# Layer norm of two token blocks ahead of attention, of two in pieces between exps; x laid out by blocks

**Trace summary.** How to read it: one execution, slowest core, us unless ns; L and a number is a source line. 1 busy time by engine, 2 the same in 40 slices (tenths; PEclk the granted TensorE clock), 3 DMA queues, 4 the chain that set the end, 5 groups by cost and what they waited for, 6 DMA issues and landing times.

```text
span 849.9 us, 13976 instructions; the slowest of 8 cores (847.0 to 849.9 us)
## 1 busy us (share of the span) xinstructions
PE 820.3 (97%) x4704; PEld 380.7 (45%) x4704; DVE 318.0 (37%) x400; ACT 332.2 (39%) x388; POOL 101.4 (12%) x152
## 2 busy tenths in 40 slices
PE   7689999999999999999999999999999999999998
PEld 3234334545555545444444444444444444444443
DVE  2455455644675655853111222222111221112222
ACT  1357889998998996332111110000111111110000
POOL 8000001220330232022000000000301000000000
PEclk9799999999999999999999999999999999999999
DMA  8999933000000003068412221000843131001223
GB/s 119 158 168 205 216 115 100 3 1 2 2 2 2 2 2 50 1 87 126 62 26 50 33 43 25 1 1 0 119 80 51 25 50 26 1 1 49 100 109 138
DMA packets 25760, 49.92 MB, mean 59 GB/s; under 512 B 1760, under 2 KB 5856, under 8 KB 25696
## 3 DMA queue, kind: packets, MB, share of 16 engines
q0 software_dynamic: 17264, 32.25, 24.8%
q1 hardware_dynamic: 8432, 16.78, 5.9%
HBM read 72.88 MB, written 8.39 MB: 96 GB/s over the span
## 4 chain that ended last, share of the span: by engine, by line
PE 93%; DMA 2%; issue 1%; DVE 1%; ACT 1%; POOL 1%; DVEq 0%; ACTq 0%; POOLq 0%
PE pm L657 20%; PE pu L358 14%; PE ps L596 13%; PE ps L601 13%; PE ps L334 8%; PE pu L601 7%; PE pu L596 6%; PE pm L397 4%; PE pm L386 2%; DMA xr<-wq 2%; PE pm L321 1%; PE pm L244 1%; PE pm L291 1%; PE pm L407 1%; PE pm L427 1%
## 5 line engine op out<-in xcount | busy, mean ns | idle before, releaser
L686 ACT ACTIVATE att<-ps 128x1024 bf16<-128x1024 f32 x256 | 250.1, 1028 | 46.0 <-PE ps L334 42.6
L657 PE MATMUL pm<-hid,att 128*128 128x512 bf16 x768 | 166.1, 379 | 2.3 <-DVE hid L917 2.3
L358 PE MATMUL pu<-att,kvt 64*128 64x512 bf16 x1024 | 156.3, 376 | 0.0
L713 ACT ACTIVATE kva<-ps 128x512 bf16<-128x512 f32 x64 | 38.0, 596 | 247.2 <-PE ps L596 247.2
L334 PE MATMUL ps<-att,kva 64*128 64x512 bf16 x512 | 108.6, 380 | 9.9 <-ACT att L686 2.7
L657 PEld LDWEIGHTS pm<-hid,att 128*128 128x128 bf16 x768 | 75.0, 98 | 93.3 <-issue 3.2
L917 DVE SCALAR_TENSOR_TENSOR hid<-ps,kva 128x512 bf16<-128x512 f32 x64 | 44.1, 691 | 159.1 <-PE ps L601 159.1
L951 DVE TENSOR_TENSOR xr<-pm,xr 128x512 f32<-128x512 f32 x64 | 44.3, 692 | 124.1 <-PE pm L657 124.1
L358 PEld LDWEIGHTS pu<-att,kvt 64*128 64x128 bf16 x1024 | 59.4, 93 | 45.6 <-issue 26.4
L334 PEld LDWEIGHTS ps<-att,kva 64*128 64x128 bf16 x512 | 31.6, 93 | 65.1 <-issue 50.1
L596 PE MATMUL ps<-xh,wat 128*128 128x512 bf16 x256 | 60.5, 379 | 0.0
(11 more groups left out here) (105 smaller groups left out, 691.9 us busy)
## 6 DMA issues: line engine op xcount, KB each, us to landing
xr<-x SPq DMA_DIRECT2D x4, 2048.0 KB, 18.6
out<-xr SPq DMA_DIRECT2D x7, 1024.0 KB, 4.4
att<-wd POOLq DMA_DIRECT2D x24, 256.0 KB, 12.3
xh<-x POOLq DMA_DIRECT2D x4, 1024.0 KB, 25.6
xr<-wq POOLq DMA_DIRECT2D x8, 512.0 KB, 41.1
hid<-wo POOLq DMA_DIRECT2D x8, 512.0 KB, 67.1
wgu<-wg POOLq DMA_DIRECT2D x12, 256.0 KB, 4.6
wgu<-wu POOLq DMA_DIRECT2D x12, 256.0 KB, 5.4
```

The costliest lines, as they stand in the source:

```text
L358: m = e.matmul((UA, UB)[hd], kvt[ROWS[r], kc * 192 + hd * 64:kc * 192 + hd * 64 + 128], PT[s % NP][ROWS[r], hd * 512:(hd + 1) * 512], star ...
L657: m = e.matmul((M0, M1)[i % 2], WD[:, c * 1024 + o * 128:c * 1024 + (o + 1) * 128], hid_at(c, tb), start=(c == 0), stop=(c == NHALF - 1))
L686: e.activation(PT[s % NP], PS[s % 2], AF.Exp, scale=SC_ATTN).then_inc(a_exp, 1)
L713: e.activation(SILU[n % 4], GU[n % 3][0], AF.Silu, scale=INV127).then_inc(a_silu, 1)
```

**Timings so far.**

| what | before |
|---|---|
| time, median of 3 runs | 851.88 us (851.31 to 852.55) |
| time of the profiled execution | 851.4 us |
| its span on the slowest core | 849.9 us |
| TensorE (PE) busy | 820.3 us, 97% |
| ScalarE (ACT) busy | 332.2 us, 39% |
| VectorE (DVE) busy | 318.0 us, 37% |
| loads through the GpSimd queue | 32.25 MB as written |
| first pair of query weights (`wq`) landed | 23.1 us after the start |
| mean granted TensorE clock, 8 cores | 0.994 to 1.000 |

**Computes.**

```python
x = x + attn(layernorm(x))     # x: 2048 tokens x 1024 per core
x = x + ffn(layernorm(x))      # layernorm: (x - mean) / sqrt(var + 1e-5)

def attn(x):                   # 8 heads of 256, keys and values through a latent of 64
    q = x @ Wq.T;  kv = x @ Wkv_down.T
    k = kv @ Wk_up.T;  v = kv @ Wv_up.T
    return softmax(q @ k.T / 16) @ v @ Wo.T

def ffn(x):                    # hidden 3072, int weights scaled by 1/127
    return (silu(x @ wg.T) * (x @ wu.T)) @ wd.T
```

**Change tried.** The tensor x comes in a layout by blocks, so that each partition reads 16 KB in one piece for a block instead of eight pieces of 2 KB. The queue order was x0, `wkv`, `wku`, two of `wq`, x1, x2, x3; it becomes x0, `wkv` (half its size, no duplicate columns), x1, a quarter of `wku`, two of `wq`, x2, x3, the rest. Blocks 0 and 1 are normed ahead of step 0, block 1 in PSUM tiles of its own. The mean, the mean of squares and the latent of block 2 are issued as halves of four chunks after single steps; those of block 3 partly. The latent, formerly one product with duplicated columns, is two products per chunk of 64 columns each. The folded query weights are copied as two halves. Warm-up products go from 40 to 28, with six more between the first products of block 0. At the start of each set of down products TensorE waits for the hidden chunk of its own block instead of all four; the last down product, its addition and its store go in two halves of 256 tokens.

```diff
-N_WARM = 40
+N_WARM = 28
+SQ_ACT = (1024, 2048, 0, 1024)
...
-    x_d = nc.dram_tensor("x", [D, T], F32, kind="ExternalInput").ap()
+    x_d = nc.dram_tensor("x", [NTB, 128, NCH * 512], F32, kind="ExternalInput").ap()
-    wkv_d = nc.dram_tensor("wkv", [128, 1024], F32, kind="ExternalInput").ap()
+    wkv_d = nc.dram_tensor("wkv", [128, 512], F32, kind="ExternalInput").ap()
...
+    MEAN1 = [M0, PS[1][:, 0:512], M0, M1]
+    MSQ1 = [M1, PS[1][:, 512:1024], M1, M0]
+    KEYS1 = [UA, UA, M0, M1]
+    TURN1 = [UB, UB, M0, M1]
...
-            e.memset(att[:, 0:1024], 0.0).then_inc(g_zero, 1)
-            for tb in range(NTB):
-                e.dma_start(out=xh[:, tb * 4096:(tb + 1) * 4096].rearrange("p (c n) -> p c n", c=NCH),
-                            in_=x_v[:, :, tb * 512:(tb + 1) * 512]).then_inc(d_xb[tb], 16)
-                if tb == 0:
-                    e.memset(avg, 1.0 / 1024.0).then_inc(g_init, 1)
-                    e.memset(ident, 0.0).then_inc(g_init, 1)
-                    e.dma_start(out=WKV, in_=wkv_d).then_inc(d_wkv, 16)
-                    e.dma_start(out=WKU, in_=wku_d).then_inc(d_wku, 16)
-                    e.dma_start(out=WQ[0], in_=wq_d[0]).then_inc(d_wq[0], 16)
-                    e.dma_start(out=WQ[1], in_=wq_d[1]).then_inc(d_wq[0], 16)
+            e.memset(PT[NP - 1], 0.0).then_inc(g_zero, 1)
+            def load_x(tb):
+                e.dma_start(out=xh[:, tb * 4096:(tb + 1) * 4096], in_=x_d[tb]).then_inc(d_xb[tb], 16)
+            load_x(0)
+            e.memset(avg, 1.0 / 1024.0).then_inc(g_init, 1)
+            e.dma_start(out=WKV, in_=wkv_d).then_inc(d_wkv, 16)
+            load_x(1)
+            e.dma_start(out=WKU[:, 0:256], in_=wku_d[:, 0:256]).then_inc(d_wku, 16)
+            e.dma_start(out=WQ[0], in_=wq_d[0]).then_inc(d_wq[0], 16)
+            e.dma_start(out=WQ[1], in_=wq_d[1]).then_inc(d_wq[0], 16)
+            e.memset(kvt.rearrange("p (k c) -> p k c", c=192)[:, :, 64:128], 1.0).then_inc(g_init, 1)
+            load_x(2)
+            load_x(3)
+            e.dma_start(out=WKU[:, 256:1024], in_=wku_d[:, 256:1024]).then_inc(d_wku_rest, 16)
             for p in range(1, NPAIR):
...
+            for part in (0, 1):
+                e.wait_ge(v_down, 2 * NCH * NTB + part)
+                at = (NTB - 1) * 512 + part * 256
+                e.dma_start(out=out_d[o * 128:(o + 1) * 128, at:at + 256],
+                            in_=xr_at(o, NTB - 1)[:, part * 256:part * 256 + 256]).then_inc(d_out, 16)
...
+            def mean(n, M, lo=0, hi=NCH):
+                for c in range(lo, hi):
                     m = e.matmul(M, avg, xh_at(c, n % NTB), start=(c == 0), stop=(c == NCH - 1))
-                m.then_inc(p_mean, 1)
+                if hi == NCH:
+                    m.then_inc(p_mean, 1)
...
-            def kv(tb):
+            def kv(tb, lo=0, hi=NCH):
                 e.wait_ge(d_wkv, 16)
-                if tb > 0:
+                if tb == 1:
+                    e.wait_ge(v_kv, 1)
+                if tb >= 2:
                     e.wait_ge(a_msq, tb + 1)
-                for c in range(NCH):
-                    m = e.matmul(UA if tb == 0 else M0, WKV[:, c * 128:(c + 1) * 128], xh_at(c, tb),
-                                 start=(c == 0), stop=(c == NCH - 1))
-                m.then_inc(p_kv, 1)
+                    e.wait_ge(v_mb, tb + 1)
+                M = KEYS1[tb]
+                for c in range(lo, hi):
+                    for half in (slice(0, 64), slice(64, 128)):
+                        m = e.matmul(M[half, :], WKV[:, c * 64:(c + 1) * 64], xh_at(c, tb),
+                                     start=(c == 0), stop=(c == NCH - 1))
+                if hi == NCH:
+                    m.then_inc(p_kv, 1)
...
-                e.wait_ge(d_wku, 16)
+                e.wait_ge(d_wku if p == 0 else d_wku_rest, 16)
-                m.then_inc(p_wat, 1)
+                    if c % 4 == 3:
+                        m.then_inc(p_wat, 1)
...
-            for i in range(N_WARM):
-                e.matmul(PS[0][:, 0:512], att[:, 0:128], att[:, 0:512], start=True, stop=True)
+            keep_busy(N_WARM)
             first_mean(0)
+            keep_busy(2)
             first_mean_sq(0)
+            keep_busy(4)
             kv(0)
             kv_turn(0)
+            first_mean(1)
+            first_mean_sq(1)
             e.wait_ge(v_var, 1)
             e.wait_ge(a_msq, 1)
+            e.wait_ge(v_mb, 1)
             fold_q(0)
-            queries(0, M1)
+            kv(1)
+            queries(0, PS[0][:, 0:512])
+            kv_turn(1)
             for h in range(NKC):
-                if h in (4, 8, 12):
-                    kv(h // 4)
-                    kv_turn(h // 4)
+                if h == 1:
+                    e.wait_ge(v_var, 2)
+                    e.wait_ge(v_mb, 2)
+                    e.wait_ge(a_msq, 2)
+                if h == 8:
+                    e.wait_ge(v_var, 3)
+                    first_mean(3)
+                    kv_turn(2)
+                if h == 12:
+                    kv(3)
+                    kv_turn(3)
                 attend(0, h)
-                if h in (1, 5, 9):
-                    first_mean(h // 4 + 1)
-                if h in (3, 7, 11):
-                    first_mean_sq(h // 4 + 1)
+                if h in (1, 2):
+                    e.wait_ge(v_wat, 2)
+                    first_mean(2, 4 * h - 4, 4 * h)
+                if h in (3, 4):
+                    first_mean_sq(2, 4 * h - 12, 4 * h - 8)
+                if h in (6, 7):
+                    kv(2, 4 * h - 24, 4 * h - 20)
+                if h in (9, 10):
+                    e.wait_ge(v_kvt, 3)
                 if h == 13:
                     e.wait_ge(v_kvt, NTB)
                     e.wait_ge(v_var, NTB)
                     fold_q(1)
...
+            def last_down(o, tb):
+                for part in (0, 1):
+                    if part == 1:
+                        e.wait_ge(v_down, 2 * NCH * NTB - 1)
+                    for c in range(NHALF):
+                        m = e.matmul((M1, M0)[part][:, 0:256], WD[:, c * 1024 + o * 128:c * 1024 + (o + 1) * 128],
+                                     hid_at(c, tb)[:, part * 256:part * 256 + 256],
+                                     start=(c == 0), stop=(c == NHALF - 1))
+                    m.then_inc(p_down, 1)
...
-                        e.wait_ge(v_h, FFN_HALF * (half + 1))
                         e.wait_ge(v_var, 2 * NTB)
+                    if i < NTB:
+                        e.wait_ge(v_h, FFN_HALF * (half + 1) - NTB + 1 + tb)
+                    if n == 2 * NCH * NTB - 1:
+                        last_down(o, tb)
+                        continue
...
-            square(0)
-            square_mean(0)
-            rstd(0)
-            for tb in range(NTB):
-                for kc in range(4):
-                    expo(4 * tb + kc)
-                    if tb + 1 < NTB and kc == 1:
-                        square(tb + 1)
-                    if tb + 1 < NTB and kc == 2:
-                        square_mean(tb + 1)
-                if tb + 1 < NTB:
-                    rstd(tb + 1)
+            for tb in (0, 1):
+                square(tb)
+                square_mean(tb)
+                rstd(tb)
+            for s in range(NKC):
+                expo(s)
+                if s == 3:
+                    square_mean(2)
+                if s == 6:
+                    rstd(2)
+                if s == 7:
+                    square(3)
+                if s == 8:
+                    square_mean(3)
+                if s == 11:
+                    rstd(3)
...
-                e.wait_ge(p_wat, p + 1)
-                e.tensor_copy(wat[:, p * 1024:(p + 1) * 1024], PM).then_inc(v_wat, 1)
+                for half in (0, 1):
+                    e.wait_ge(p_wat, 2 * p + half + 1)
+                    e.tensor_copy(wat[:, p * 1024 + half * 512:p * 1024 + half * 512 + 512],
+                                  (M0, M1)[half]).then_inc(v_wat, 1)
...
-            for tb in range(NTB):
-                square(tb)
-                first_chain(tb)
-                kv(tb)
-                kv_turn(tb)
-                if tb == 0:
-                    fold_q(0)
-                    queries(0, M1)
+            square(0)
+            first_chain(0)
+            kv(0)
+            kv_turn(0)
+            square(1)
+            first_chain(1)
+            fold_q(0)
+            kv(1)
+            queries(0, PS[0][:, 0:512])
+            kv_turn(1)
+            square(2)
+            first_chain(2)
+            kv(2)
+            square(3)
+            kv_turn(2)
+            first_chain(3)
+            kv(3)
+            kv_turn(3)
...
+                    if half == 1 and i == NCH * NTB - 1:
+                        last = xr_at(o, tb)
+                        e.tensor_add(last[:, 0:256], M1[:, 0:256], last[:, 0:256]).then_inc(v_down, 1)
+                        e.wait_ge(p_down, 2 * NCH * NTB + 1)
```

(144 more changed lines are left out.)

4 lines of the change are left out of this document (1 added, 3 removed).

**Predicted.** TensorE with waits for small VectorE and ScalarE steps was taken to bound attention's start. 9 us there plus 2 and 0.35 in the FFN made 11.4: 840.5 us, or 846 at 3 in 10, hence 841.5, between 837 and 847.

**After the run.** The edit saved 1.2% of the run time.

The changed kernel takes 841.38 us (median of 4 runs, 840.76 to 842.16) against 851.74 us before (median of 4, 851.31 to 852.55): a ratio of 0.9878, 95% interval 0.9861 to 0.9895, or 10.4 us less.

The account below looks back on a forecast made before the run.

Parts of the forecast that it names:

- attention's start: First scores of attention: forecast at 31 to 33 us, against 30.75 us before.
- the first unit: Attention's crowded stretch, 31 to 75 us: 10 us less forecast, before subtracting 1 us for attention starting later.
- the FFN's ends: FFN: 2 of 2.3 us of waits on the last hidden chunk go, and halving the last addition saves 0.35 us.
- a microsecond charged for a chance that did not come true: Latent: 840.5 us raised to 841.5 for a 3 in 10 chance that its 64-column products run singly.
- Block 1 ahead of attention: Block 1's mean, mean of squares and latent, about 6 us, leave attention's stretch for the wait where TensorE idles.
- The later start: Ahead of attention: x1 before the query weights adds about 0.7 MB, or 4 us at 173 GB/s; 1 us charged.
- the giving back: Loads ahead of attention: contiguous rows of x return two or three of the 4 us of delay.
- Idle time and half clock: Attention's stretch: 3 us off 7.1 us of TensorE idle time, and 1 to 2 us for passes at half clock.
- The 64-column halves: Latent products: halves run in pairs, 840.5 us; one after the other, 1.9 us more for each of three blocks, 846 us; 3 in 10.
- The way the prediction named: Slower case, about 853 us: query weights 4.4 us late, latent halves singly (5.7 us), idle time unchanged; slower given 0.04.

**Why the prediction was right in its sum, and where its terms failed.**

**The sum.** Forecast were 841.5 us, measured 841.38. The sign, size and range held, but that the sum came out to 0.1 us is luck: attention's start was forecast 3.4 us too early, and the first unit (1.1 us more than forecast), the FFN's ends (0.2) and a microsecond charged for a chance that did not come true stood against it; the last 1.1 us is how far the medians lie further apart than the two executions that were profiled.

**The main cause.** Attention's first unit holds fewer products and less idle time, because block 1's norm left it and the norms of blocks 2 and 3 stand at better places. All stages here are means over the eight cores. The stretch from the first score product to the first fold of `Wo`, a fixed mark in the second unit, fell from 54.5 to 43.4 us, by 11.1 us: TensorE's busy time in it from 46.7 to 40.2 us, its idle time from 7.8 to 3.2 us. Attention itself started 4.4 us later (33.75 against 29.32 us), and from the mark to the end, where the FFN's ends are, 764.6 us became 762.05. That makes 9.2 us between the two profiled executions; between the medians it is 10.4. Put back one at a time, with blocks 2 and 3 as whole passes at their old places and block 1 still ahead the kernel took 848.9 us, 7.5 us more, and with the FFN's ends alone put back 844.59 us, 3.2 us more. The two add up to 10.7 us, so that moving block 1 ahead, the new load order, the layout and the paired latent net about nothing beside them. The copy of the folded weights in halves, the new split of the squares and the added products on zeros have no run of their own.

**Block 1 ahead of attention.** The prediction took 6 us out of the stretch for it. With block 1 ahead and blocks 2 and 3 at their old places the stretch shrank from 54.5 to 49.7 us, 4.8 us, little more than the later start of 4.4. But in that kernel TensorE has little to do in the first steps and its clock falls; with three products on zeros behind each of the first four steps the stretch takes 48.0 us, 6.5 less than before. So the 6 us were about right, and the move alone nets some 2 us if the clock is held. The rest of its worth is the room that it makes. Before, block 2's mean came after step 5, three steps ahead of its first use at step 8; now it starts after step 1, and block 3's mean is computed while block 2's keys are still to be transposed. The new places with block 1 left inside the unit were not run.

**The later start.** The prediction charged 1 us: 4 us for 0.7 MB more in front of the query weights, less two or three that contiguous rows of x would give back. Attention was forecast at 31 to 33 us and started at 33.75 us on average, 35.58 on the slowest core. The first part holds: 4.4 us later. The failed step is the giving back. With x in its old pieces of 2 KB the kernel took 841.62 us, and attention started only 0.2 us later. The contiguous rows do let the first product on x0 start 1.1 us sooner, but most of that is gone by the first scores: on four of the eight cores TensorE then waits 2.1 to 3.1 us for the query weights, and the way from their fold to the first scores takes 7.4 to 7.5 us at a granted clock of 0.77 instead of 5.8 to 5.9 at 1.00. Also, the start of 30.75 us was read from the core with the latest start before; the mean, 29.3 us, would have been the better base. As for the rate, the queue wrote 148 GB/s in attention's first four steps and 178 in the next four, and it reads two bytes of f32 per byte of bf16 written (the profile's 72.61 MB of reads are the 8.39 MB of the residual and twice the 32.12 MB that this queue wrote), so 296 to 356 GB/s. The Trainium skill, in "DMA: Bandwidth & Descriptors", section "Specifications", gives about 358 GB/s of HBM for each core and 512 B as the least transfer for full rate. By that page 2 KB pieces are already long enough; the time with the old layout, with its 26048 packets instead of 18880, agrees, and the 356 GB/s stay just under its limit. That the bytes read set the pace is argued from this and not shown: ahead of the first fold the queue wrote only 154 GB/s (6 to 28 us, core 4), 308 read.

**Idle time and half clock.** Forecast were 3 us less idle time and 1 to 2 us of clock, beside block 1's 6 us: 10 us in all. The stretch gave 11.1 us. Idle time fell by 4.6 us, so that term was too small; the products took 6.5 us less, where block 1 and the clock together were forecast at 7 to 8. Of the 6.3 us between whole passes at the old places and the changed kernel (49.7 to 43.4), the clock is 1.8 (to 48.0 with products on zeros), the places, with the tiles and orders that go with them, 4.0 (to 43.95 with whole passes at the new places), and the cutting 0.5. At the old places each block has one chain of variance, logarithm, exponential, scaling of the keys and transposition, 3.6 us from the end of the mean of squares to the next scores (49.24 to 52.82 us on the slowest core), of which the latent's products fill 1.9; and the first steps leave TensorE without work, so that a mean pass of 1.9 us took 3.16. In the changed kernel TensorE no longer waits for block 2's chain, but still 1.1 us for block 3's. Half clock did not go away either: it moved ahead of attention, where block 1's latent took 3.0 us instead of 1.9 on the slowest core, behind a wait of 2.9 us for the query weights.

**The 64-column halves.** Forecast was a 3 in 10 chance that they run one after the other. They run in pairs: 16 products of the first block's latent took 1.92 us, and 8 of full width took 1.89 before (timelines of core 0, before and after):

```profile
19.36 1.89 PE L305 MATMUL pu<-xh,xr 128*128 128x512 bf16 x8 [0.92 <-DVE xh L748]
```

```profile
16.87 1.92 PE L323 MATMUL pu<-xh,xr 128*64 128x512 bf16 x16
```

The Trainium skill, in "TensorEngine Tiling (Array Packing)", section "Tiling Modes", lists 128x64 as two independent tiles, and this agrees. The microsecond charged for that chance was another error that stood against the later start. It was also not what the prediction's own numbers give: 3 in 10 of 5.7 us is 1.7 us, hence 842.2 and not 841.5.

**The FFN's ends.** Forecast were 2.35 us. Putting them back cost 3.2 us, but from the fold of `Wo` to the end the changed kernel is 2.6 us shorter than the one before, which is nearer what the change gained: the trace before shows 2.3 us of waits on the last hidden chunk, and all of it goes; the addition that ends the kernel fell from 0.69 to 0.42 us. The ends of the two chains, before and after:

```profile
846.79 0.69 DVE xr L951
```

```profile
837.88 0.42 DVE xr L1031
```

**Slower after all?** The way the prediction named (weights 4.4 us late, halves single, idle time unchanged) had its first condition come true, with the fold of the query weights 4.3 us later (27.1 against 22.8), and neither of the others.

**What to carry to other kernels.**

A stage taken out of a crowded stretch is a gain only if its inputs get ahead of everything else for free; here its bytes pushed the next inputs back by 4.4 us, most of what it freed, and the larger gain came from what the freed steps allowed for the stages that stayed. When a norm feeds keys, count the steps between its mean and its first use and fill them with the products of the next block; compare that with cutting passes into halves only afterwards (4.0 us against 0.5 here). Time stages on all cores, from mark to mark: the slowest core before and after need not be the same, and a stretch that agrees within 0.1 us on most cores (43.0 to 43.1 on six of eight here) settles what times with 1 to 2 us of spread leave open. With one matrix of query weights less ahead of attention, it started 2.4 us sooner on average, and the kernel gained 1.4 us, because three cores hardly gained and one met a later wait.

**What the runs showed of the hardware that was not expected.**

A quarter fewer DMA packets (18880 instead of 26048) for the same bytes changed the time by 0.2 us, within noise, though the first block of x was in use 1.1 us sooner (12.3 instead of 13.4 us): five of the eight cores then waited 2.0 to 3.1 us for the next weights, and on four of these the clock from there to attention was 0.77 on average and cost 1.6 us. And the granted clock fell inside attention, not only at the start. With blocks 2 and 3 as whole passes at their old places TensorE was busy for 2.40 of 4.45 us between the exps of the first steps, and the 5.8 us behind them ran at a mean of 0.57, with a mean pass at 3.16 us instead of 1.9, though TensorE was busy all through them; products on zeros between those steps kept the clock at 1.00 and made the stretch 1.8 us shorter.
